# Feed-forward adapters: each batch loads its own low-rank adapter through a table, and the way down and the way up take another layout

**Trace summary.** The page is one execution under the profiler, slowest core; times in us unless marked ns, Lnnn a source line. Parts: engine busy times, 40 slices in busy tenths (PEclk is TensorE's granted clock), DMA queues, the critical chain, the costliest instruction groups (busy, mean ns, idle before and its releaser), DMA issues.

```text
span 1643.5 us, 29335 instructions
## 1 busy us (share of the span) xinstructions
PE 1602.9 (98%) x9056; PEld 1294.8 (79%) x9056; DVE 1032.2 (63%) x1887; ACT 761.1 (46%) x2653; POOL 759.8 (46%) x600
## 2 busy tenths in 40 slices
PE   7999999999999999999999999999987999999998
PEld 6888888888888777777777777777766877878777
DVE  7544456556464466666666666666677676676674
ACT  5221212222224567777777777777762333333332
POOL 5302203113031455555555555555556657667675
PEclk9999999999999999999999999999989999999999
DMA  8876767868787655555555555555641222122121
GB/s 285 231 222 174 198 204 211 242 207 231 244 216 214 180 152 153 153 153 153 153 153 153 153 153 153 153 153 153 202 167 52 78 76 102 63 90 90 63 102 51
DMA packets 206549, 260.47 MB, mean 158 GB/s; under 512 B 18241, under 2 KB 159169, under 8 KB 206498
## 3 DMA queue, kind: packets, MB, share of 16 engines
q1 hardware_dynamic: 206498, 259.81, 55.1%
HBM read 175.85 MB, written 83.91 MB: 158 GB/s over the span
## 4 chain that ended last, share of the span: by engine, by line
PE 77%; DVE 7%; POOL 7%; issue 5%; DMA 1%; ACT 1%; POOLq 0%; SPq 0%; DVEq 0%; ACTq 0%
PE bank L706 31%; PE bank L765 21%; PE bank L730 7%; PE bank L844 7%; PE bank L719 6%; PE bank L746 4%; POOL x L1631 3%; POOL a_full L1617 3%; DVE a_op_lo L1402 2%; DVE stats L1369 1%; PE bank L801 1%; DVE parts L1411 1%; PE bank L860 1%; DMA bo_row<-in_bo 1%; DMA cT_raw<-in_ctx 1%
## 5 line engine op out<-in xcount | busy, mean ns | idle before, releaser
L979 ACT ACTIVATE probs<-bank,neg_max 128x128 f32<-128x128 f32 x1024 | 362.8, 366 | 183.2 <-DVE neg_max L1283 183.2
L1564 POOL TENSOR_TENSOR probs<-probs,inv_sum 128x512 f32<-128x512 f32 x256 | 266.7, 1042 | 375.6 <-DVE inv_sum L1289 375.6
L1280 DVE TENSOR_REDUCE row_max<-bank 128x4 f32<-128x512 f32 x256 | 175.9, 687 | 109.7 <-PE bank L719 109.7
L979 ACT ACTIVATION_READ_ACCUMULATOR probs<-bank,neg_max 128x1 f32 x1024 | 207.7, 203 | 0.0
L1631 POOL TENSOR_TENSOR x<-x,parts 128x512 f32<-128x512 f32 x128 | 176.5, 1400 | 58.1 <-ACT parts L1062 52.0
L706 PE MATMUL bank<-xT_hi,wq_hi 128*128 128x512 f32 x512 | 200.5, 392 | 2.1 <-DVE v_out L1167 2.1
L706 PE MATMUL bank<-xT_lo,wq_hi 128*128 128x512 f32 x512 | 199.4, 389 | 0.0
L706 PE MATMUL bank<-xT_hi,wq_lo 128*128 128x512 f32 x512 | 199.2, 389 | 0.0
L844 PE MATMUL bank<-w_op_hi,a_op_hi 128*128 128x512 f32 x448 | 180.5, 403 | 4.8 <-POOL w_op_lo L1537 3.7
L730 PEld LDWEIGHTS bank<-ident,probs 128*128 128x128 f32 x1024 | 120.3, 140 | 82.2 <-issue 33.4
L844 PE MATMUL bank<-w_op_lo,a_op_hi 128*128 128x512 f32 x448 | 175.6, 392 | 0.0
(11 more groups left out here) (120 smaller groups left out, 3446.9 us busy)
## 6 DMA issues: line engine op xcount, KB each, us to landing
q_stack<-queries SPq DMA_DIRECT2D x96, 512.0 KB, 6.7
cT_raw<-in_ctx SPq DMA_DIRECT2D x32, 512.0 KB, 6.6
x_nat<-in_x SPq DMA_DIRECT2D x32, 512.0 KB, 6.6
queries<-ring_hi SPq DMA_DIRECT2D x64, 256.0 KB, 2.7
queries<-ring_lo SPq DMA_DIRECT2D x64, 256.0 KB, 3.6
x_in<-in_x SPq DMA_DIRECT2D x32, 512.0 KB, 8.7
attended<-x_out SPq DMA_DIRECT2D x32, 512.0 KB, 7.9
x<-attended SPq DMA_DIRECT2D x32, 512.0 KB, 3.6
```

The lines of the kernel that those rows point to most:

```text
L979: ins = nc.scalar.activation(m.probs[s % 4][:, j, :], m.score_ps[s % 2][:, j * P:(j + 1) * P], ACT.Exp, bias=m.neg_max[:, s, j:j + 1], sca ...
L1280: nc.vector.tensor_reduce(m.row_max[:, s, :], m.score_ps[s % 2][:, :].rearrange("p (g k) -> p g k", g=GROUPS), AX_X, ALU.max).then_inc(g.r ...
L1564: nc.gpsimd.tensor_tensor(m.probs[s % 4][:, :, :], m.probs[s % 4][:, :, :], m.inv_sum[:, s, :].unsqueeze(2).broadcast_to([P, GROUPS, P]), ...
```

**Timings so far.**

| | before |
|---|---|
| median of 3 executions (lowest to highest), us | 1643.33 (1642.75 to 1645.78) |
| the profiled execution: time, us | 1645.25 |
| the profiled execution: span, us | 1643.5 |
| granted TensorE clock, mean | 0.995 |
| TensorE matmul busy, share of the span | 98% |
| VectorE busy | 63% |
| ScalarE busy, GpSimd busy | 46%, 46% |
| TensorE busy from 1260 to 1600 us | 335.27 of 340 us |
| VectorE, GpSimd busy from 1260 to 1600 us | 233.12, 227.91 of 340 us |
| DMA share from 1260 to 1600 us | 0.24 |

**Computes.**

```python
y = jnp.einsum('bsd,od->bso', x, weight) + bias            # 1024 -> 1024
seg = jnp.searchsorted(lora_start_indices, jnp.arange(B), side='right') - 1
adapter_idx = jnp.clip(seg - 1, 0, lora_A.shape[0] - 1)    # 3 adapters of rank 16
A = lora_A[adapter_idx]
Bw = lora_B[adapter_idx]
lo = jnp.einsum('bsr,bor->bso', jnp.einsum('bsd,brd->bsr', x, A), Bw) * LORA_SCALE
use_lora = (seg > 0)[:, None, None]
return y + jnp.where(use_lora, lo, 0)
...
x = x + jnp.tanh(g_ffn[0]) * ffn(layernorm(x))
```

**Change tried.**

`lora_down` multiplies each batch only by its own adapter. The adapter's first column is read by SyncE from a table that VectorE makes at the start, and a pair's four loads bring the adapter's 16 columns in twice for each batch. The four column quarters of the array take batch 0 even, batch 0 odd, batch 1 even and batch 1 odd parts. `split_u` needs no mask. The split `lora_b` is stored to HBM as four stacks of 50 rows (high, low, high, and two rows of bias), and each batch loads its own stack ahead of its way up, so that `lora_up` is one matmul a block. The split of `lora_b` itself moves from the first pair to the last batches of the attention.

```diff
+    def store_stacks():
+        sp.wait_ge(g.lb_hi, 1)
+        sp.wait_ge(g.lb_lo, 1)
+        for row, t in ((0, m.lb_hi), (RANK, m.lb_lo), (2 * RANK, m.lb_hi)):
+            for n in range(ADAPTERS):
+                sp.dma_start(m.lb_dram[1 + n, row:row + RANK, :],
+                             t[n * RANK:(n + 1) * RANK, :].bitcast(F32)).then_inc(g.lb_stored, DMA)
...
+    def load_la(i):
+        if not i.within(PAIRS):
+            return
+        need(sp, g.u_done, i.n)
+        for b in range(2):
+            column = sp.value_load(m.adapter[0:1, 0, bass.ds(i.n * 2 + b, 1)], min_val=0, max_val=LR - RANK)
+            src = args["lora_a_t"][:, bass.ds(column, RANK)].rearrange("(k p) r -> p k r", p=P)
+            for n in range(2):
+                sp.dma_start(m.la[b][:, :, n * RANK:(n + 1) * RANK], src).then_inc(g.la_loaded, DMA)
+    def load_lb(i, b):
+        if not i.within(PAIRS):
+            return
+        need(sp, g.f_done, i.n * 4 - 2 + 2 * b)
+        stack = sp.value_load(m.adapter[0:1, 1, bass.ds(i.n * 2 + b, 1)], min_val=0, max_val=ADAPTERS)
+        src = m.lb_dram[bass.ds(stack, 1), :, :].rearrange("a r n -> (a r) n")
+        sp.dma_start(m.lb[b][0:STACK, :].bitcast(F32), src).then_inc(g.lb_loaded[b], DMA)
...
         if a.at(BATCHES - 1):
             load_wf(A12)
             load_x1(Step(0), 0)
             load_wf(S1)
+            store_stacks()
             load_x1(Step(0), 1)
             load_wf(S4)
         if a.at(BATCHES):
+            sp.wait_ge(g.lb_stored, STACK_STORES * DMA)
+            sp.wait_ge(g.lb_zeroed, 3)
+            for b in range(2):
+                load_lb(Step(0), b)
...
     def feed_forward(i):
         for k in range(2):
             store_out(i + (-1), k)
+            if not i.at(0):
+                load_lb(i, k)
             load_x1(i + 1, k)
+        load_la(i + 1)
...
-    def lora_down(i, b):
+    def lora_down(i):
...
-        need(pe, g.x2_full, i.n * 4 + 2 * b + 2)
+        need(pe, g.la_loaded, (i.n + 1) * 4 * DMA)
+        need(pe, g.x2_full, i.n * 4 + 4)
         need(pe, g.u_lo, i.n * 2)
-        for k in range(KC):
-            row = LO_ROW * (k % 2)
-            mm = nc.tensor.matmul(m.u_ps[row:row + LR, b * P:(b + 1) * P], m.la[:, k, :], m.x2_full[b][:, k, :],
-                                  start=(k < 2), stop=(k >= KC - 2))
+        for k in range(0, KC, 2):
+            for q in range(4):
+                b, odd = divmod(q, 2)
+                mm = nc.tensor.matmul(m.u_ps[q * 2 * RANK:(q + 1) * 2 * RANK, b * P:(b + 1) * P], m.la[b][:, k + odd, :],
+                                      m.x2_full[b][:, k + odd, :], start=(k == 0), stop=(k == KC - 2))
...
-        if i.at(0) and q == 0:
-            pe.wait_ge(g.lb_lo, 1)
+        need(pe, g.lb_loaded[b], (i.n + 1) * DMA)
...
-        nc.tensor.matmul(ps[:, :], m.uT[b][:, :], m.lb_hi[:, cols], start=(q == 3), stop=False)
-        nc.tensor.matmul(ps[:, :], m.uT[b][:, :], m.lb_lo[:, cols], start=False,
-                         stop=True).then_inc(g.f_done, 1)
+        nc.tensor.matmul(ps[:, :], m.uT[b][:, :], m.lb[b][:, cols], start=(q == 3), stop=True).then_inc(g.f_done, 1)
...
-        u_sum = m.u_ps[0:LR, (2 + b) * P:(3 + b) * P]
-        need(dve, g.u_done, i.n * 2 + 2)
-        nc.vector.tensor_scalar(m.u_odd[:, :], m.u_ps[LO_ROW:STACK, cols], m.mask[LO_ROW:STACK, bass.ds(n, 1)], None,
-                                ALU.mult).then_inc(g.u_odd, 1)
+        even, odd = (slice((2 * b + n) * 2 * RANK, (2 * b + n + 1) * 2 * RANK) for n in range(2))
+        need(dve, g.u_done, i.n + 1)
+        nc.vector.tensor_copy(m.u_odd[even, :], m.u_ps[odd, cols]).then_inc(g.u_odd, 1)
         need(dve, g.u_odd, n + 1)
-        nc.vector.scalar_tensor_tensor(out=u_sum, in0=m.u_ps[0:LR, cols], scalar=m.mask[0:LR, bass.ds(n, 1)],
-                                       in1=m.u_odd[:, :], op0=ALU.mult, op1=ALU.add).then_inc(g.u_sum, 1)
+        need(dve, g.u_lo, n)
+        nc.vector.tensor_tensor(m.u_sum[:, :], m.u_ps[even, cols], m.u_odd[even, :], ALU.add).then_inc(g.u_sum, 1)
         need(dve, g.u_sum, n + 1)
         need(dve, g.f_done, i.n * 4 - 2 + 2 * b)
-        nc.vector.tensor_copy(m.uT[b][0:LR, :], u_sum).then_inc(g.u_hi, 1)
+        nc.vector.tensor_copy(m.uT[b][0:2 * RANK, :], m.u_sum[:, :]).then_inc(g.u_hi, 1)
         need(dve, g.u_hi, n + 1)
-        nc.vector.tensor_tensor(m.uT[b][LO_ROW:STACK, :], u_sum, m.uT[b][0:LR, :], ALU.subtract).then_inc(g.u_lo, 1)
+        nc.vector.tensor_tensor(m.uT[b][2 * RANK:3 * RANK, :], m.u_sum[0:RANK, :], m.uT[b][0:RANK, :],
+                                ALU.subtract).then_inc(g.u_lo, 1)
```

More of the change, by code:

```diff
@@ L28 @@
 LR = ADAPTERS * RANK
-LO_ROW = 64
-STACK = LO_ROW + LR
+BIAS_ROW = 3 * RANK
+STACK = BIAS_ROW + 2
+ADAPTER_STACKS = ADAPTERS + 1
 DMA = 16
@@ L156, in __init__ @@
             self.a_full.append(home(f"a_full{o}", [P, KC // 2, P], F32, (at + 2) * KB))
-        self.lb_raw = home("lb_raw", [P, EMBED], F32, 28 * KB)
+        self.lb_raw = home("lb_raw", [P, EMBED], F32, 92 * KB)
+        self.lb_hi, self.lb_lo = (home(f"lb_{t}", [P, EMBED], F32R, at * KB) for t, at in (("hi", 96), ("lo", 92)))
         self.cT, self.xT = ([home(f"{n}_{t}", [P, KC, QUAD, P], F32R, at[i] * KB) for i, t in enumerate(("hi", "lo"))]
@@ L166, in __init__ @@
         self.out_sb = self.x1_out
-        self.lb_hi, self.lb_lo = (home(f"lb_{t}", [P, EMBED], F32R, (24 + 4 * i) * KB) for i, t in enumerate(("hi", "lo")))
+        self.lb = [home(f"lb{i}", [P, EMBED], F32R, (24 + 4 * i) * KB) for i in range(2)]
         self.x_nat = [home(f"x_nat{i}", [P, EMBED], F32, at * KB) for i, at in enumerate((164, 168, 188, 192))]
@@ L183, in __init__ @@
         self.values = pair("values", [P, KVD])
-        self.la = sb("la", [P, KC, LR])
         self.uT = pair("uT", [P, P], F32R)
-        self.u_odd = home("u_odd", [LR, P], F32, 88 * KB)
+        self.u_odd = home("u_odd", [P, P], F32, 88 * KB)
+        self.u_sum = home("u_sum", [2 * RANK, P], F32, 89 * KB)
         self.bq_col = sb("bq_col", [P, KC])
@@ L190, in __init__ @@
         self.bv_row = sb("bv_row", [P, KVD])
+        self.la = [sb("la0", [P, KC, 2 * RANK]), self.bv_row[:, :].rearrange("p (k r) -> p k r", k=KC)]
         self.gates = sb("gates", [P, 2])
         self.tanhs = sb("tanhs", [P, 2])
-        self.mask = sb("mask", [P, BATCHES])
+        self.adapter = sb("adapter", [P, 2, BATCHES], I32)
         self.row_f = sb("row_f", [P, 1])
@@ L206, in __init__ @@
         self.begun = home("begun", [P, BATCHES], F32, 156 * KB)
-        self.row_step, self.begun_at = (home(n, [P, 1], F32, at * KB) for n, at in (("row_step", 157), ("begun_at", 158)))
+        self.adapter_f = home("adapter_f", [P, 2, BATCHES], F32, 157 * KB)
         bank = [ctx.enter_context(nc.psum_tensor(f"bank{i}", [P, HALF], F32)) for i in range(8)]
@@ L219, in __init__ @@
         self.x1_dram = nc.dram_tensor("attended", (BATCHES, P, EMBED), F32).ap()
+        self.lb_dram = nc.dram_tensor("adapter_stacks", (ADAPTER_STACKS, STACK, EMBED), F32).ap()
 class Signals:
@@ L264, in __init__ @@
         self.la_loaded = sem("la_loaded")
-        self.lb_zeroed, self.lb_loaded, self.lb_hi, self.lb_lo = (
-            sem(n) for n in ("lb_zeroed", "lb_loaded", "lb_hi_ready", "lb_lo_ready"))
+        self.lb_zeroed, self.lb_in_loaded, self.lb_hi, self.lb_lo, self.lb_stored = (
+            sem(n) for n in ("lb_zeroed", "lb_in_loaded", "lb_hi_ready", "lb_lo_ready", "lb_stored"))
+        self.lb_loaded = two("lb_loaded")
         self.ones_set = sem("ones_set")
@@ L323 @@
 LAST = Step(QUADS - 1)
+MASK_STEPS = 8 + ADAPTERS
+STACK_STORES = 3 * ADAPTERS + 3
 ALL_GROUPS = QUADS * QUAD_GROUPS
@@ L583, in load_x1 @@
         sp.dma_start(m.x1[tile][:, :], src).then_inc(g.x1_loaded[tile], DMA)
+    def store_stacks():
[5 more added lines that the diff above has]
+                             t[n * RANK:(n + 1) * RANK, :].bitcast(F32)).then_inc(g.lb_stored, DMA)
+        sp.dma_start(m.lb_dram[0, 0:BIAS_ROW, :], m.lb_hi[64:64 + BIAS_ROW, :].bitcast(F32)).then_inc(g.lb_stored, DMA)
+        for row, t in ((BIAS_ROW, m.lb_hi), (BIAS_ROW + 1, m.lb_lo)):
+            sp.dma_start(m.lb_dram[:, row, :], t[LR:LR + ADAPTER_STACKS, :].bitcast(F32)).then_inc(g.lb_stored, DMA)
+    def load_la(i):
[14 more added lines that the diff above has]
+        sp.dma_start(m.lb[b][0:STACK, :].bitcast(F32), src).then_inc(g.lb_loaded[b], DMA)
     def attention(a):
@@ L608, in attention @@
             load_values(a + 1)
-        if a.at(1):
-            sp.dma_start(m.la[:, :, :], args["lora_a_t"].rearrange("(k p) r -> p k r", p=P)).then_inc(g.la_loaded, DMA)
         if a.at(BATCHES - 2):
             sp.wait_ge(g.lb_zeroed, 1)
-            for rows, src in ((slice(0, LR), args["lora_b_t"]), (slice(LR, LR + 1), args["bias"].unsqueeze(0)),
-                              (slice(LO_ROW, STACK), args["lora_b_t"])):
-                sp.dma_start(m.lb_raw[rows, :], src).then_inc(g.lb_loaded, DMA)
```

(65 more changed lines are left out.)

**Effect.** Change in run time: +0.46%.

The changed kernel takes 1651.51 us (median of 6, 1648.9 to 1653.31), the kernel before 1644.62 us (median of 6). The ratio is 1.0046, with a 95% interval from 1.0034 to 1.0057: slower by 6.9 us, not faster.

What follows compares the result with a forecast made beforehand. The prediction took a feed-forward loop through several engines as the bound. Fifteen turns of 0.76 us (0.46 matmuls, 0.3 split) make 11.4 us, plus 0.5 us at the end: 1631.5 us, with 1623 to 1641 to hold 8 times in 10.

Steps and rivals of the forecast that it cites:

- a loop through TensorE, VectorE, GpSimd and again VectorE: Feed-forward, from one pair's first way up to the next: claimed to bound the stage, one turn taking 25.48 us.
- two of the four removed matmuls: Feed-forward way up: second matmuls of blocks 0 and 1, claimed on the loop, 0.23 us each, saving 0.46 us a turn.
- the split of u: VectorE's four steps before the next way up, 1.64 us: fewer rows, two steps less on PSUM, estimated 0.3 us saved.
- the small loads of la, four a pair: Feed-forward queue: four new loads of 1,024 64-byte pieces each, claimed to take about 8 us and fit in a turn.
- The way to the other side: Feed-forward: small loads take 12.6 us each, kernel near 2000 us; at 7 us each, about 1700; chance of slower 0.12.
- the change of stage: Start of the feed-forward: lora_b's split leaves the first pair, stack stores and loads come between weight loads; taken as even.
- The gain at the end: Last two blocks, at the kernel's end: claimed to give 0.5 us.

**Why the prediction was wrong.**

The prediction was 1631.5 us, and the kernel took 1651.51 us, 6.9 us more than before. The main cause is one detail of the change: the sum of u (the result of the way down, its even and odd parts added) moved from PSUM to SBUF. The last two of the four steps in which VectorE splits it into `uT` then have their sources in SBUF only, and they are held until GpSimd's additions end. For batch 0 they take 0.53 to 0.63 and 1.25 us in place of 0.28 and 0.28. With the sum put back in PSUM, and all else as changed, the kernel took 1632.89 us, 18.6 us less and 11.1 us faster than before. The other way round, moving the sum to SBUF in the kernel before cost it 14.7 us.

- That a loop through TensorE, VectorE, GpSimd and again VectorE sets the turn (the time from one pair to the next), not TensorE's busy share: right. TensorE's busy time from 1260 to 1600 us fell from 335 to 309 us and the kernel became slower; its wait for `uT` grew from 7.6 to 20.0 us, and its wait for ScalarE's copy from 0.6 to 16.3 us.
- That two of the four removed matmuls give 0.46 us a turn: somewhat too much. From the first way up to VectorE's sum after product S2, the stretch that holds both, a turn became 0.37 us shorter (10.47 to 10.11 us, means of twelve turns). With the sum back in PSUM the second matmuls of all four blocks are worth 0.20 us a turn (and 4.6 us of time, measured by doing each block's way up twice): there TensorE's order of work, with its wait for ScalarE, limits the turn as well.
- That the split of u would become 0.3 us shorter because it has fewer rows and "two steps less on PSUM": this is the step that failed. From the start of the split to the next way up it took 2.64 us in place of 1.59, 1.05 longer. Shorter by 0.37 at the matmuls and by 0.18 ahead of the split (the first step, now without the mask, starts 0.03 us behind VectorE's statistics in place of 0.21), and longer by 1.05, a turn grew by 0.50 us, from 25.49 to 25.99. From the first pair's way up to the sixteenth's that was 6.9 us. Between 0.3 saved and 1.05 lost lie 1.35 us a turn, and fifteen turns of that are 20 us, about the whole distance from 1631.5 to 1651.51; the smaller misses nearly cancel. The forecast counted two operands leaving PSUM as a gain and left out what GpSimd does at that moment. With the sum in PSUM the split took 1.38 us, 0.21 less than before, nearly all of it in the first two steps, which have fewer rows and no mask.
- That the small loads of la, four a pair, fit in the turn: right. They land about 3 us after their issue, and leaving 60 of the 64 out of the changed kernel gave 1650.09 us, no gain that stands out of the scatter. The way to the other side that the prediction named, loads of 7 to 12.6 us each, was thus not the one taken. Whether the larger loads of the stacks cost a little was not measured by itself.
- That the change of stage (the split of `lora_b` leaves the first pair, stores and loads of stacks come in) comes out even: not settled. The changed kernel's profile reached its first way up 3.03 us sooner, but profiles of kernels that are alike up to there differ by as much. The gain at the end, forecast at 0.5 us, was 0.33: from the last pair's first way up to the end 17.80 us before and 17.47 after.

That the kernel with the sum in PSUM, 1632.89 us, came so close to the forecast is in part luck. Its turn was 0.68 us shorter than before where 0.76 was forecast, but the matmuls gave 0.20 of it and not 0.46, and the rest of the change 0.48 and not 0.30.

The trace of before had the warning. There VectorE's subtraction of a 128x512 tile took 674 to 694 ns with one source in PSUM (48 of them) and 676 to 1781 ns with both in SBUF (64 of them), in the same stage beside the same GpSimd: the shortest of each are alike, and only the second kind is ever longer. And GpSimd's additions from 1420.23 to 1422.75 us lay over the split of batch 0 already, where its last two steps, reading PSUM, took 0.28 us each; with the sum in SBUF and nothing else changed, one of the two took about 1.25 us in every turn.

The Trainium skill, "SBUF — State Buffer", section "Who interferes with whom", states the rule: a VectorE instruction with two SBUF inputs contends with a GpSimd instruction that reads SBUF, copies and casts can, where their operands allow it, use both of VectorE's ports and then contend as well, and the one that comes later waits for the other's whole instruction. The traces agree: the held cast and the held subtraction each ended 0.08 to 0.15 us behind the end of a GpSimd addition, and with a PSUM source both took 0.28 us under the same additions.

**What to carry to other kernels.**

Before moving a small intermediate between PSUM and SBUF, look at what GpSimd does at that moment: a step that reads only SBUF can be held until a GpSimd instruction has ended (here 1.25 us in place of 0.28), and on the loop that sets the turn this is paid in every turn. When a VectorE instruction's duration differs between two places of the same turn at the same shape, suspect that it is held, and compare its end with the ends of GpSimd's instructions; the profile books the wait as its busy time, not as idle time, so it does not show among the waits of VectorE. When a change is a bundle, price each of its edits on the loop, the ones that look like housekeeping too.

**What the runs showed of the hardware.**

- A held VectorE instruction is shown as busy: VectorE's two last steps of the split took 30.1 us (19.9 + 10.2, 26 of each) from 1260 to 1600 us with the sum in SBUF against 14.7 us (7.4 + 7.3, 26 of each) before, with fewer rows.
- A cast of 32x128 to `uT` took 0.21 us from SBUF while GpSimd was idle, 0.28 us from PSUM, and 0.53 to 0.63 us from SBUF while GpSimd was adding.
- The way down in four column quarters took 1.0 us a pair (32 matmul instructions, 1410.89 to 1411.90 us); in two column groups it took 1.9 us (32 matmul instructions, 1411.51 to 1413.40 us). The turn did not become shorter by it: TensorE's wait for ScalarE's copy, later in the same pair, grew by about 1 us a pair.
- A load of 1,024 pieces of 64 bytes landed 2.5 to 3.2 us after its issue in the feed-forward (medians); the one of 1,024 pieces of 192 bytes, issued among other loads in the attention, had taken 12.6 us.
